# A mixture-of-experts stage in which five slots start on part of the tokens

### Which function is being tuned?

```python
def _L0_ffn_ref(x, router_w, w1, b1, w2, b2, gamma, beta):
    K = 2
    logits = xf @ router_w                      # xf: 1025 different tokens, 128 wide
    gate_vals, idx = jax.lax.top_k(logits, K)   # 2 of 8 experts for each token
    gates = jax.nn.softmax(gate_vals, axis=-1)
    for e in range(E):
        h = jax.nn.relu(xf @ w1[e] + b1[e]) @ w2[e] + b2[e]
        y = _layernorm(xf + h, gamma[e], beta[e])
        w = jnp.sum(jnp.where(idx == e, gates, 0.0), axis=-1)
        out = out + w[:, None] * y
```

### What does the change do?

Five slots are now chosen from the counts of the first two parts of the routing (768 tokens of patches and the class token): slots that these tokens alone fill. They wait for 12 scatters, the other 18 for all 16. The beta products move from ahead of the slots into the final sums. Three slots stay on chip in place of four, and 20 are sent. Eight products of zeros stand ahead of the slots in place of ten. VectorE's and TensorE's work on the last two groups of attention and on the routing is put in another order. The token columns and beta tables are made by GpSimd earlier.

```diff
+AHEAD_T = CT + CT // 2
+AHEAD_ROWS = K * (AHEAD_T * P + 1)
+EARLY = -((EXPERTS * (P - 1) - AHEAD_ROWS) // P)
+LATE = SLOTS - EARLY
-LOCAL = 4
+LOCAL = 3
 SENT = SLOTS - LOCAL
...
-        WARM, KEEP_WARM, REWARM = 16, [11, 10, 4, 8], 10
+        WARM, KEEP_WARM, REWARM = 16, [11, 10, 4, 8], 8
...
         def load_rows(queue, j, tile_j):
             queue.wait_ge(cls_dispatched, 16 * K)
-            queue.wait_ge(dispatched, 16 * K * TILES)
+            queue.wait_ge(dispatched, 16 * K * AHEAD_T)
+            if j >= EARLY:
+                queue.wait_ge(dispatched_last, 16 * K * (TILES - AHEAD_T))
...
-            sp.wait_ge(gT_done, 4)
-            sp.wait_ge(o_ps, GROUPS - 1)
-            sp.wait_ge(squared, GROUPS - 1)
-            for j in range(FIXED):
-                sp.dma_start(packed[j], pack[:, j, :]).then_inc(pack_loaded[j], 16)
...
+            sp.wait_ge(early_done, 1)
+            for j, expert_j in enumerate(early_values(mybir.EngineType.SP, early_expert, EXPERTS - 1)):
+                sp.dma_start(packed[j], pack[:, bass.ds(expert_j, 1), :].rearrange("p a n -> p (a n)")
+                             ).then_inc(pack_loaded[j], 16)
...
             sp.wait_ge(slots_done, 2)
...
+            for j in range(EARLY, SLOTS):
+                if j < SENT:
+                    load_rows(sp, j, tile_at(j - EARLY))
                 load_pack(j)
...
-            act.wait_ge(slots_done, 2)
-            first_tiles = [j * SEG for j in range(FIXED)] + list(four_values(mybir.EngineType.Activation, tile_of, 0, EXPERTS * SEG))
-            for j in range(FIRST_ROWS):
-                load_rows(act, j, first_tiles[j])
+            act.wait_ge(early_done, 2)
+            for j, tile_j in enumerate(early_values(mybir.EngineType.Activation, early_tile, EXPERTS * SEG)):
+                load_rows(act, j, tile_j)
...
             head_sums(2)
-            mix(2)
             places(0)
             gates(0)
+            mix(2)
             head_sums(3)
-            mix(3)
             residual_sums(2)
             normalise_group(2)
+            mix(3)
+            choose(1)
+            rank_tables(1)
             residual_sums(3)
-            choose(1)
+            places(1)
+            gates(1)
             normalise_group(3)
-            rank_tables(1)
-            gates(1)
-            places(1)
+            early_tiles()
             choose(2)
             rank_tables(2)
+            taken_tiles()
             gates(2)
             places(2)
-
-            dve.wait_ge(gate_set, PARTS)
...
-            slot_tiles()
-
-            dve.wait_ge(beta_ps, 1)
...
+            late_tiles()
...
-            pe.wait_ge(token_cols_set, 1)
             keep_warm(REWARM, 7)
-            pe.wait_ge(slots_done, 2)
             pe.wait_ge(w2_loaded, 16)
-            pe.wait_ge(base_done, 3)
+            pe.wait_ge(count_steps, 1)
+            pe.wait_ge(full_steps, 1)
+            pe.wait_ge(place_done, PARTS)
             turn_slots(0)
...
             pe.wait_ge(hid_done, FT * SLOTS)
+            pe.wait_ge(beta_sel_done, NT)
+            for m, (a, b) in enumerate(PIECES):
+                mm(ps[:, SUM_BANK[m], 0:(b - a) * P], gateT[0:E1, :], beta_sel[0:E1, a:b, :].rearrange("p t d -> p (t d)"),
+                   start=True, stop=False)
             for n in range(LOCAL):
                 pe.wait_ge(picked, n + 1)
```

More of the change, by code:

```diff
@@ L55 @@
 PACK = HIDDEN + FT + 2 * P
[L56 removed]
+NW, ROW_SEMS = 10, 12
+PICK_AT = [8, 11, 14]
 LN1_EPS, LN2_EPS, ATT_EPS, MOE_EPS = 1e-5, 1e-5, 1e-8, 1e-6
@@ L174, in vit_tower @@
         thr = sb("thr", [P, EXPERTS, NT])
-        seg_tiles = sb("seg_tiles", [P, EXPERTS])
+        seg_next = sb("seg_next", [P, EXPERTS])
         slot = sb("slot", [P, SLOTS])
+        full = sb("full", [P, EXPERTS, FULL_T])
+        full_of = sb("full_of", [P, EXPERTS])
+        full_upto = sb("full_upto", [P, EXPERTS])
+        full_skip = sb("full_skip", [P, EXPERTS])
+        taken_upto = sb("taken_upto", [P, EXPERTS + 1])
+        taken = sb("taken", [P, EXPERTS + 1])
+        early_past = sb("early_past", [P, EARLY, EXPERTS - 1])
+        early_skipped = sb("early_skipped", [P, EARLY, EXPERTS - 1])
+        early_expert_f = sb("early_expert_f", [P, EARLY])
+        early_tile_f = sb("early_tile_f", [P, EARLY])
+        early_expert = sb("early_expert", [P, 8], I32)
+        early_tile = sb("early_tile", [P, 8], I32)
         iota = sb("iota", [P, NT, EXPERTS])
@@ L196, in vit_tower @@
         tiles_upto = sb("tiles_upto", [P, EXPERTS])
+        left = sb("left", [P, EXPERTS])
         spare = sb("spare", [P, EXPERTS])
[L198 to L201, removed]
+        past = sb("past", [P, LATE, EXPERTS - 1])
+        expert_f = sb("expert_f", [P, LATE])
+        skipped = sb("skipped", [P, LATE, EXPERTS - 1])
+        tile_f = sb("tile_f", [P, LATE])
         expert_of = sb("expert_of", [P, 32], I32)
@@ L399, in load_pack @@
                              ).then_inc(pack_loaded[j % NW], 16)
-            for j in range(FIXED, FIRST_ROWS):
+            for j in range(EARLY, SLOTS):
+                if j < SENT:
+                    load_rows(sp, j, tile_at(j - EARLY))
                 load_pack(j)
[L403 to L411, removed]
+                if EARLY + 1 <= j < EARLY + 1 + LOCAL:
+                    local = SENT + j - EARLY - 1
+                    load_rows(sp, local, tile_at(local - EARLY))
             for n in range(len(PIECES)):
@@ L446, in _ @@
             nc.gpsimd.memset(blank[:, :, P:P + 1].bitcast(U32), SKIP).then_inc(blank_set, 1)
-            pool.wait_ge(pow_const, 1)
+            pool.wait_ge(f_parts, 2)
+            pool.wait_ge(f_abs_done, 1)
+            pool.wait_ge(w_done, 4)
+            pool.wait_ge(b_done, 1)
+            nc.gpsimd.iota(token_cols, [[1, NT * P]], 0, 0, allow_small_or_imprecise_dtypes=True).then_inc(token_cols_set, 1)
+            pool.wait_ge(body_in, 16)
+            for t in range(NT):
+                nc.gpsimd.tensor_scalar(beta_sel[0:E1, t, :], bd("beta_rep", E1), bd("sel", E1)[:, t:t + 1], None, ALU.mult
+                                        ).then_inc(beta_sel_done, 1)
             def dispatch(t, c):
@@ L973, in places, with step @@
                 nc.vector.tensor_scalar(row_at[:, :, a:b], place_k[:, :, a:b], float(NOWHERE), None, ALU.add).then_inc(row_at_done, 1)
-            def slot_tiles():
+            def early_tiles():
+                def step(n):
+                    dve.wait_ge(full_steps, n)
+                dve.wait_ge(full_ps, 1)
+                dve.wait_ge(tables_set, TABLES)
+                nc.vector.scalar_tensor_tensor(out=full[:, :, :], in0=ps[:, FULL_BANK, 0:EXPERTS].unsqueeze(2).to_broadcast([P, EXPERTS, FULL_T]),
+                                               scalar=float(1 - P), in1=thr[:, :, 0:FULL_T], op0=ALU.add, op1=ALU.is_gt).then_inc(full_steps, 1)
+                step(1)
+                nc.vector.tensor_reduce(full_of[:, :], full[:, :, :], AX.X, ALU.add).then_inc(full_steps, 1)
+                step(2)
+                nc.vector.tensor_tensor_scan(full_upto[:, :], ones[:, 0:EXPERTS], full_of[:, :], 0.0, ALU.mult, ALU.add
+                                             ).then_inc(full_steps, 1)
+                nc.vector.tensor_scalar(full_skip[:, :], full_of[:, :], -1.0, float(SEG), ALU.mult, ALU.add).then_inc(full_steps, 1)
+                step(4)
+                nc.vector.tensor_tensor(early_past[:, :, :], slot[:, 0:EARLY].unsqueeze(2).to_broadcast([P, EARLY, EXPERTS - 1]),
+                                        full_upto[:, 0:EXPERTS - 1].unsqueeze(1).to_broadcast([P, EARLY, EXPERTS - 1]), ALU.is_ge
+                                        ).then_inc(full_steps, 1)
+                step(5)
+                nc.vector.tensor_reduce(early_expert_f[:, :], early_past[:, :, :], AX.X, ALU.add).then_inc(full_steps, 1)
+                nc.vector.tensor_tensor(early_skipped[:, :, :], early_past[:, :, :],
+                                        full_skip[:, 0:EXPERTS - 1].unsqueeze(1).to_broadcast([P, EARLY, EXPERTS - 1]), ALU.mult
+                                        ).then_inc(full_steps, 1)
+                step(7)
+                nc.vector.tensor_copy(early_expert[:, 0:EARLY], early_expert_f[:, :]).then_inc(early_done, 1)
+                nc.vector.tensor_reduce(early_tile_f[:, :], early_skipped[:, :, :], AX.X, ALU.add).then_inc(full_steps, 1)
+                step(8)
+                nc.vector.tensor_tensor(early_tile[:, 0:EARLY], early_tile_f[:, :], slot[:, 0:EARLY], ALU.add).then_inc(early_done, 1)
@@ new lines, in taken_tiles @@
+            def taken_tiles():
+                dve.wait_ge(full_steps, 3)
+                nc.vector.tensor_scalar(taken_upto[:, 1:EXPERTS + 1], full_upto[:, :], float(EARLY), None, ALU.min).then_inc(full_steps, 1)
+                dve.wait_ge(full_steps, 9)
+                nc.vector.tensor_tensor(taken[:, 0:EXPERTS], taken_upto[:, 1:EXPERTS + 1], taken_upto[:, 0:EXPERTS], ALU.subtract
```

(71 more changed lines are left out.)

78 lines of the change are left out of this document (36 added, 42 removed).

### What does the profiler show before the change?

One profiled execution on the slowest core, in us unless ns is written; L12 is line 12 of the kernel. 1 busy time (PEld: TensorE's weight loads), 2 busy tenths in 40 slices (PEclk: granted clock), 3 DMA queues, 4 the chain that ended last, 5 costly groups with the idle time before them and its releaser, 6 DMA issues. The chain is left out here.

```text
span 149.8 us, 3834 instructions
## 1 busy us (share of the span) xinstructions
PE 130.5 (87%) x1176; PEld 113.5 (76%) x1176; DVE 107.3 (72%) x438; ACT 73.0 (49%) x214; POOL 55.3 (37%) x89
## 2 busy tenths in 40 slices
PE   7999978999898999726778489999999899999980
PEld 7945964798767899515773088999999899999980
DVE  1389999759755867877776302588899988999870
ACT  5435224626428263125770002688778878788100
POOL 8700000000000003077667813057677687684010
PEclk9999996899999999965555556999999999999999
DMA  5999599999990005911111536647889995011706
GB/s 132 274 422 394 227 384 402 355 296 303 247 255 14 2 4 177 322 71 54 54 37 55 114 150 140 163 147 195 250 261 271 332 342 215 26 35 47 287 3 142
DMA packets 16487, 28.47 MB, mean 190 GB/s; under 512 B 1857, under 2 KB 9942, under 8 KB 16340
## 3 DMA queue, kind: packets, MB, share of 16 engines
q1 hardware_dynamic: 13732, 25.43, 52.9%
q0 software_dynamic: 1152, 2.07, 4.1%
q10 hardware_dynamic: 1584, 0.73, 2.3%
HBM read 19.55 MB, written 12.09 MB: 211 GB/s over the span
## 5 line engine op out<-in xcount | busy, mean ns | idle before, releaser
L1425 PE MATMUL ps<-w_all,hid 128*128 (+1 forms) x184 | 24.7, 278 | 0.8 <-ACT hid L668 0.7
L1425 PEld LDWEIGHTS ps<-w_all,hid 128*128 128x128 f32 x184 | 22.4, 192 | 1.6 <-issue 1.3
L487 POOL DMA_INDIRECT back<-kTm,xg x16 | 16.6, 1038 | 13.1 <-ACT kTm L677 8.2
L455 POOL DMA_INDIRECT rows<-x2k,row_at x16 | 15.9, 996 | 11.7 <-issue 10.3
L668 ACT ACTIVATE hid<-ps,D 128x128 f32<-128x128 f32 x48 | 13.5, 362 | 13.1 <-PE ps L1406 13.1
L462 POOL TENSOR_TENSOR ex<-e_base,dlt 128x5 f32<-128x5 f32 x1 | 1.2, 1209 | 49.9 <-DVE dlt L926 49.9
L1149 PE MATMUL ps<-zeros 128*128 128x128 f32 x86 | 12.7, 311 | 2.6 <-POOL SQ L474 2.6
L1149 PEld LDWEIGHTS ps<-zeros 128*128 128x128 f32 x86 | 12.1, 224 | 3.6 <-POOL SQ L474 3.1
L1056 DVE COPY xgT<-ps 128x128 f32<-128x128 f32 x23 | 6.6, 288 | 10.4 <-PE ps L1398 9.5
L1406 PE MATMUL ps<-xgT,D 128*128 128x128 f32 x96 | 12.9, 278 | 0.0
L668 ACT ACTIVATE hid<-ps,last_parts 128x128 f32<-128x128 f32 x44 | 12.4, 364 | 0.0
(11 more groups left out here) (232 smaller groups left out, 288.3 us busy)
## 6 DMA issues: line engine op xcount, KB each, us to landing
rows<-blank SPq DMA_DIRECT2D x8, 589.5 KB, 6.8
D<-pack SPq DMA_DIRECT2D x12, 386.0 KB, 4.7
last_parts<-pack SPq DMA_DIRECT2D x11, 386.0 KB, 4.8
pack<-w1b SPq DMA_DIRECT2D x1, 2064.0 KB, 16.7
w_all<-w SPq DMA_DIRECT2D x1, 2048.0 KB, 12.1
back<-zeros SPq DMA_DIRECT2D x1, 1152.0 KB, 8.7
xg<-rows SPq DMA_DIRECT2D x16, 65.5 KB, 2.1
xT_oT<-patches SPq DMA_DIRECT2D x2, 512.0 KB, 5.8
```

Source lines behind the costliest of these rows:

```text
L455: nc.gpsimd.indirect_dma_start(rows, bass.IndirectOffsetOnAxis(ap=row_at[:, k, t:t + 1], axis=0), x2k[:, t, k, :], None, bounds_check=EXPE ...
L487: nc.gpsimd.indirect_dma_start(back, bass.IndirectOffsetOnAxis(ap=xg[j][:, P:P + 1].bitcast(U32), axis=0), z[j], None, bounds_check=P * K ...
L1425: last = mm(ps[:, 6 + j % 2, 0:P], hid[j % 2][:, f, :], w2_all[:, bass.ds(expert_j, 1), f, :].rearrange("p a n -> p (a n)"), start=(f == 0 ...
```

### How long did it take before?

| What | Value |
|---|---|
| time, median of 3 runs | 151.6 us (150.83 to 154.62) |
| time of the profiled execution | 151.6 us |
| its span | 149.8 us |
| TensorE (PE) busy | 130.5 us, 87% |
| VectorE (DVE) busy | 107.3 us, 72% |
| ScalarE (ACT) busy | 73.0 us, 49% |
| GpSimd (POOL) busy | 55.3 us, 37% |
| share of the chain of waits: sixteenth scatter's DMA | 2.9% of the span |
| granted TensorE clock, 64 to 91.5 us | 0.50 to 0.53 |
| granted TensorE clock, 95 to 149 us | 1.00 |

### Did it help?

Change in run time: +2.8%.

The changed kernel takes 156.9 us (median of 12 executions, 154.06 to 160.11); the kernel before took 151.65 us beside it (median of 12, 149.26 to 157.73). The ratio is 1.0281, with an interval of 1.0213 to 1.0349: slower by nearly 3%. The profiled execution of the changed kernel took 157.02 us with a span of 155.2 us, 5.4 us more than the 149.8 us of before.

The account below looks back on a forecast made before the run. The prediction took GpSimd's scatters to bound the kernel where the change acts. Its terms, -4.5 (start) + 0.5 (slot five) + 1.5 (tail) - 0.5 (comparison) = -3.0 us, gave 148.6 us, between 145.8 and 151.2.

Parts of the forecast that it names:

- 4.5 us for the start: Start of the slots: waiting for the twelfth scatter removes 4 x 1.28 = 5.1 us, of which 4.5 us was taken as gain.
- VectorE's ten small steps: Routing: early-slot steps of about 0.24 us each, ahead of the last part, delay its counts and last four scatters about 2.4 us.
- The clock: Slot 0: TensorE's clock still low, costing some 4 us; with the longer tail 152.5 us; slower by over 2%: chance 0.07.
- early slots that run dry: Early slots: they run out before late rows and weights arrive; named with the low clock as strongest way to a slower kernel.
- 0.5 us at slot five: Slot five: 0.5 us lost, as its weights are requested only after the last scatter has landed.
- +1.5 us: End: one more slot sent through memory, one send step of 1.7 us later, lengthens the tail by about 1.5 us.
- 0.5 us for a comparison that goes: Picking rows: the fourth comparison is dropped, saving 0.5 us.

### Why was the prediction wrong?

The main cause: the change moves five weight loads of 386 KB each from a quiet stretch (56.7 to 58.5 us) into the one where the scatter that slot 0 waits for, and then slot 0's rows, have to land (79.7 to 82.5 us). The scatter then takes 6.48 us in place of 4.36 us and the rows 4.04 us in place of about 2 us, so that a scatter begun 4.3 us earlier has slot 0's rows there no earlier (90.96 us, against 90.92 us). For the landing this was shown in both directions, for the time in one. With the loads put back alone, the changed kernel's scatter landed in 2.48 us and the rows in 2.00 us, and the first of its second products came 9.65 us after the start of the scatter in place of 15.7 us, though the time came down by about 1% only, which is not clear of noise. With the loads alone put late into the kernel before, the landings were 6.71 and 3.57 us, and it went from 151.2 to 159.6 us. As the changed kernel is written, the early slots' weights cannot be requested sooner, because which experts they belong to is known only from the counts.

That removes the gain. What makes the kernel slower than before, 5.4 us by the spans of the two profiled executions and about 4.2 us by the ratio of the times, is then added on top, by the two traces: 1.9 us for a cold start of the slots, 0.9 us within the slots, 2.6 us at the end. The forecast was 3.0 us less.

Point by point:

- **"4.5 us for the start"**, the gain forecast because slot 0 waits for the twelfth scatter in place of the sixteenth, is the step that failed; it was 0. The count of scatters was right: four scatters of 1.28 us are no longer waited for, and of these 5.1 us the twelfth scatter's start kept 4.3 us, since it began at 80.21 us, 0.83 us later than before's own twelfth. What the sum took for granted was that the landing behind it stays as it was. That had been 4.36 us for the sixteenth scatter, and already this was not the scatter's own time: with no weight load beside it the same kind of scatter lands in 2.5 to 2.8 us, with two in 4.0 to 4.4 us, with five in 5.9 to 6.5 us. The diff showed the five loads moving; the prediction counted only a later request for slot five's weights, and put what the moved loads do to the scatter and the rows at nothing.
- The Trainium skill, in "Trainium Kernel Development and Optimization", section "Key Constraints", says that transfers issued by SyncE, ScalarE and GpSimd run on the same 16 DMA engines and interleave. These traces agree: the loads were SyncE's, the scatters GpSimd's, the rows ScalarE's, and with the engines 0.83 to 0.86 busy the scatter and the rows landed 4.0 and 2.0 us later than without the loads.
- The Trainium skill, in "DMA: Bandwidth & Descriptors", section "Latency and other measured facts", gives the latency of an access to device memory (HBM) as 0.2 us on average and 2 us at high load. The direction agrees; the scatter's landing grew by 4.0 us here (2.48 to 6.48 us), more than that figure alone. Which part of it is latency and which is queueing in the engines, no run here separates.
- **VectorE's ten small steps** were expected to delay only the last four scatters, by 2.4 us. These began 1.75 us later than before (82.41 against 80.66 us), and the steps cost nothing at slot 0. Not seen ahead was another order: the ninth scatter began no earlier than before (76.38 against 75.55 us). By the timeline that is because ScalarE took the exponential of the second part's gates only at 74.37 us, behind another activation and a table load of 1.28 us; no run tested it.
- **The clock** was named, together with early slots that run dry, as the way to a slower kernel, with some 4 us for which no row was given and a chance of 0.07. It came, and cost 1.9 us. The products of zeros that were to keep TensorE warm ended at 85.96 us, TensorE idled 5.14 us for the rows, and the granted clock went from 0.84 (85 to 90 us) to 0.50 (90 to 95 us), the lower of its two levels, so that slot 0 ran eight products in 2.08 us. It was a consequence more than a cause: with the loads put back the clock stood at 1.00 from 90 to 95 us with the same eight products of zeros, and with the loads late the kernel before went cold too, with its ten. With 28 products of zeros TensorE was warm, and the first second product still came 13.2 us after the scatter in place of 9.65 us without the loads.
- **"0.5 us at slot five"**, the loss forecast because that slot's weights are requested only after the last scatter, held roughly for the changed kernel as it is (0.9 us in the slots), whose start was no earlier than before's. It does not hold where the slots start ahead of the last scatter's landing. With the loads put back and the end undone (four local slots again, no beta products in the final sums), they did so and then stood still for rows, and the stretch from the fourth slot's turn to the last slot's took 42.6 us, against 37.8 us before: 4.8 us lost. Weights that the kernel before asked for at 83.0 us are asked for at 93.3 us in the changed kernel, after the last scatter, since in SyncE's program they now stand behind the first late slot's rows, which may be loaded only then (91.41 us).
- **The end, "+1.5 us" for one more slot that is sent through memory, less 0.5 us for a comparison that goes**, was right in kind and too small in size: +2.6 us in the trace. Three local slots in the kernel before, with no beta products at the end, made its end 14.2 us in place of 12.2 us: the send of a twentieth slot and the load after it, not the products, set the time. The 0.5 us for the comparison never showed: before, it ran on VectorE at 126.9 us, amid the slots, where TensorE was busy throughout (5.00 of the 5 us from 125 to 130 us).

What stays open is how these terms add up in the time. With the end alone taken back in this way, the end of the trace was 2.4 us shorter, but the ratio to before was not lower (1.031 against 1.028). Putting the loads back alone removed 6 us at the start and about 1% of the time (1.019 against 1.028, with overlapping intervals, so not clear of noise). Both together came to 1.015 [0.998, 1.031]. That undoing either alone does not make the kernel as fast as before is shown; a full account of each in the time is not. That the late rows behind an early start come from late requests was read from the chain of waits and the times of the requests, not tested by a run.

### What carries over to other kernels?

The landing time of a small transfer in a profile belongs to its company as much as to the transfer: before an early start is counted as gained, list which bulk loads the change puts beside the transfers that are now the last to land. Data that depends on a late decision cannot be prefetched, so a start moved forward on part of the data also moves its loads into the tightest stretch, and pays off only if the work after the early part is supplied early as well. And where a round trip through memory already ends last, one more item on it cost its whole step in the trace (2.0 us here, for a step of the sends of 1.9 us), although a set of products went.

### What did the runs show of the hardware?

The size of the effect was unexpected. Five loads of 386 KB, with the DMA engines 0.83 to 0.86 busy over 10 us, added 4.0 us to one scatter's landing (2.48 to 6.48 us) and 2.0 us to one load of rows of 65.5 KB (2.00 to 4.04 us), between the changed kernel with the loads put back and as it is; two such loads added 1.2 to 1.9 us to the scatter and nothing to the rows (1.96 and 2.06 us).

In the changed kernel TensorE ran products of zeros for 3.68 us and then waited 5.14 us; the granted clock was 0.84 in the stretch from 85 to 90 us and 0.50 in the one after it, in which the slots began. The first eight products took 2.08 us, in place of the 1.16 us that they took at a clock of 1.00 with more products of zeros ahead of them.
